# Attention over sixteen batches: the per-engine loop written out, every wait on a constant, no dummy semaphore updates

## The chip, the core and the metric

One core of one Trainium2 chip runs the whole program in one launch. The metric is the device time of one execution in microseconds (us), taken as the median of several. The kernel before was timed at 1350.51, 1351.77 and 1354.05 us, so the median is 1351.77 us.

The engines are named as in the profile: PE (TensorE matmul), PEld (TensorE weight load), DVE (VectorE), ACT (ScalarE), POOL (GpSimd) and SP (SyncE, which only issues DMAs here). A name with a q, such as PEldq or SPq, is the instruction queue of that engine, where waits, branches and DMA issues are recorded.

## The reference

Two layers, each an attention beside a mixture of experts, on 16 batches of 256 tokens with 128 channels and 16 heads. Layer 0 is differential attention (two score maps, a head norm), layer 1 has a sliding window of 128 keys.

```python
x = L0_attn_x
xn = _layernorm(x, axis=-1)
s = _L0_attn_ref(xn, ...)     # att = softmax(q1 k1) - lam * softmax(q2 k2); y = att @ v, normed per head; y @ c_w
g = _silu(_L0_ffn_ref(xn, ...))   # top 2 of 8 experts
x = x + s * g
xn = _layernorm(x, axis=-1)
s = _L1_attn_ref(xn, ...)     # softmax over the last 128 keys, positions before the start count with score 0
g = _silu(_L1_ffn_ref(xn, ...))
x = x + s * g
```

## The kernel before

Each layer is four stages one after the other: layer norm, router, experts, attention. The change is in `build_attention`, which is called once for layer 0 (`A` = 2 score maps, 12 units per step) and once for layer 1 (`A` = 1, 6 units per step). There is no scheduler: the order of each engine's instructions is written by hand, and semaphores alone tie the engines together.

Attention is a software pipeline over `step`, from -3 to 17, 21 steps for 16 batches. In a step that has all its parts, batch `step` gets its scores and weighted values, batch `step + 1` its row maxima, batch `step + 3` its projections and its bf16 pieces, and batches `step - 1` and `step - 2` are finished. Each engine walks through the same units `n` of a step. On PE `both_scores` computes, unit by unit, the scores from which the maxima are taken (bank `s_bank`, freed by DVE through `s_free`) and the scores for the exponential (bank `t_bank`, freed by ACT through `t_free`), with lines L1116 (the mask matmuls, first of a unit) and L1117; `weigh` multiplies by the values (L1207, L1210). On ACT `exp` (L1313) empties `t_bank`, and the copies L1352 and L1353 hand the shift over. On DVE `search` (L1424) empties `s_bank`, `negate` (L1434, last of a batch's maxima) makes the shift, `split` (L1406, L1409, L1412) makes the pieces, `divide` (L1466, L1472, L1473) divides by the sums. SP sends the pieces to the stacked tiles with 12 DMAs per batch (L1063). POOL runs the head norm, a chain of small operations.

Three things carry the waits:

- `schedule` writes steps -3 to 1 out, runs steps 2 to 9 as an engine loop (`Fori`, two turns of four steps, on each engine for itself), and writes steps 10 to 17 out. In the loop the step is a register, and each wait value is worked out from it.
- `wait` waits on a semaphore. If it is followed at once by a single instruction, the wait is carried by that instruction.
- `lone_wait` waits and then adds 1 to a semaphore `passed` that nobody reads. It stands as an instruction of its own (L927).

The experts stage has its own loop and its own `lone_wait`, and isn't touched.

Of the kernel before, what the change touches and what calls it, by code (L numbers as in the profile page):

```python
# [761 lines left out]
def build_attention(nc, R, D, layer):  # L762
# [41 lines left out]
    USES = len(NAMES)  # L804

    def has(step, name):

        if not isinstance(step, int):
            return True
# [12 lines left out]
    FIRST_FULL = 2  # L822
    TURNS = (LAST - 2 - FIRST_FULL) // 4

    def maxima_of(step, n):

        batch, m = (step + 1, n + AHEAD) if n + AHEAD < UNITS else (step + 2, n + AHEAD - UNITS)
        if isinstance(batch, int) and not 0 <= batch <= LAST:
            return None
        return batch, m  # L830

    def use(step, name):

        if isinstance(step, int):
            before = sum(has(t, n) for t in range(-3, step) for n in NAMES)
            return before + sum(has(step, n) for n in NAMES[:NAMES.index(name)])
        return step * USES + (use(FIRST_FULL, NAMES[0]) - FIRST_FULL * USES + NAMES.index(name))

    with ExitStack() as ctx:
# [35 lines left out]
        passed = R.passed  # L875
# [39 lines left out]
        def bank_of(step, name):  # L915
            return G[use(step if isinstance(step, int) else FIRST_FULL, name) % 2]
# [27 lines left out]
        def _(pool):  # L944
            def copy_tokens(step, b, p):


                if not isinstance(step, int) or step >= 0:
                    lone_wait(pool, g_full, use(step - 1, "v") + 1)
                nc.gpsimd.tensor_copy(xb[p][:], R.xnT[:, bass.ds(b * SEQ, SEQ)]).then_inc(xb_ready, 1)  # L950

            def head_variance(b):
# [3 lines left out]
                def link(ins):  # L956
                    n[0] += 1
                    ins.then_inc(norm_chain, 1)
                    lone_wait(pool, norm_chain, b * NORM_LINKS + n[0])
# [3 lines left out]
                lone_wait(pool, divided, b * A + A)  # L963
# [12 lines left out]
            def head_norm(b):  # L976
# [3 lines left out]
                def link(ins):  # L980
                    n[0] += 1
                    ins.then_inc(norm_chain, 1)
                    lone_wait(pool, norm_chain, b * NORM_LINKS + n[0])
# [4 lines left out]
                lone_wait(pool, rstd_ready, b + 1)  # L988
# [5 lines left out]
                lone_wait(pool, refined, b + 1)  # L994
                nc.gpsimd.tensor_tensor(out_rows[:].rearrange("p q (h d) -> p (q h) d", d=VD), diff, wide(rstd[:]), ALU.mult).then_inc(rows_ready, 1)

            def fetch_ffn(b):
# [3 lines left out]
                lone_wait(pool, slot_ready, b + 1)  # L1001
# [6 lines left out]
            def mix_ffn(b):  # L1008

                lone_wait(pool, gathered, (b + 1) * (16 * QB * TOPK))  # L1010
# [4 lines left out]
                lone_wait(pool, mix_chain, b * 6 + 4)  # L1015
                for t in range(QB):
                    nc.gpsimd.tensor_tensor(ffn[:, t, :], chosen_y[t][0][:], chosen_y[t][1][:], ALU.add).then_inc(mix_chain, 1)
                lone_wait(pool, mix_chain, b * 6 + 6)
                pool.sem_inc(ffn_ready, 1)

            def gate(step, b):

                tiles = bass.ds(b * QB, QB)
                lone_wait(pool, g_free, use(step, "out") + 1)
                lone_wait(pool, silu_ready, b + 1)
                nc.gpsimd.tensor_tensor(s_rows[:], s_rows[:], silu[:], ALU.mult).then_inc(times_g, 1)  # L1026
                lone_wait(pool, times_g, b + 1)
# [21 lines left out]
            schedule(pool, body)  # L1049

        @block.sync
        def _(sp):
            def fill_stack(b, r):

                pieces = pieces_of[r % 2]
                lone_wait(sp, t_full, (b - 3) * BANKS)
                lone_wait(sp, pieces_ready, b + 1)
# [7 lines left out]
            def fill_shift(b, r):  # L1065
                lone_wait(sp, shift_p_ready, b + 1)
# [4 lines left out]
            def store(b):  # L1071

                lone_wait(sp, gated, b + 1)
# [9 lines left out]
            schedule(sp, body)  # L1083
# [5 lines left out]
        def _(pe):  # L1089
            def general(step, name):  # L1090

                lone_wait(pe, g_free, use(step, name) - 1)
# [79 lines left out]
            def both_scores(step, r, n, i):  # L1172
# [3 lines left out]
                if ahead:  # L1176
# [3 lines left out]
                    lone_wait(pe, s_free, b * BANKS + (2 * m + i - 1))  # L1180
                if now:
# [3 lines left out]
                    lone_wait(pe, t_free, step * BANKS + (2 * n + i - 1))  # L1185
# [6 lines left out]
            def weigh(b, p, g, part):  # L1192

                a, group = divmod(g, 2)
                if part == 0:
                    pe.wait_ge(t_free, b * BANKS + 6 * (g + 1))

                    lone_wait(pe, y_free, b * GROUPS + (g - 1))
# [404 lines left out]
```

## Time and profile before

| | |
|---|---|
| times of three executions | 1350.51, 1351.77, 1354.05 us |
| median | 1351.77 us |
| profiled execution: its span | 1353.5 us (its time outside the span isn't shown) |
| PE busy | 1071.2 us, 79% of the span |
| DVE busy | 809.8 us, 60% |
| ACT busy | 799.8 us, 59% |
| POOL busy | 615.5 us, 45% |
| mean granted TensorE clock | 0.898 of full speed (2.4 GHz) |
| attention, layer 0 | from about 336 to 711 us |
| attention, layer 1 | from about 990 to 1350 us |

The shares are means over stages that differ: in attention of layer 0 PE is busy for 334.45 of 375 us, in attention of layer 1 for 285.42 of 360 us. What a change in a stage is worth is read in that stage, from what ends last there. A full step of layer 0 takes some 28 us, one of layer 1 some 20 us.

### The profile page before, as it was taken

What the parts mean: (1) busy time and instruction counts of PE and PEld (TensorE: products, weight loads), DVE (VectorE), ACT (ScalarE), POOL (GpSimd) and SP (SyncE); (2) the same over time, 40 slices, a digit from 0 to 9 for tenths busy, and PEclk for the clock granted to TensorE, in tenths of its full rate; (3) what the DMA queues carried; (4) which work ended last, traced back from release to release, by engine and by line L of the source; (5) the groups of instructions that cost most, each with busy time, mean ns of one, the idle gap of its engine ahead of it and who ended that gap; (6) DMA issues with size and microseconds to landing.
All of it is one profiled execution on the core that took longest, in us unless ns stands there. A gap on an engine that the chain in (4) does not pass through costs nothing. (4 is left out here: it accounts for less than half of the span.)

```text
span 1353.5 us, 38128 instructions
## 1 busy us (share of the span) xinstructions
PE 1071.2 (79%) x12376; PEld 808.5 (60%) x12376; DVE 809.8 (60%) x1668; ACT 799.8 (59%) x1892; POOL 615.5 (45%) x918
## 2 busy tenths in 40 slices
PE   4359998588999798899987344999857888978885
PEld 3349998355565455556554244999824655655553
DVE  4676664568777577777751357666436664755641
ACT  4845555057777677777776342655514665656663
POOL 6256553023455456555665416655303242444443
PEclk9999999579999899999998555999958898989997
DMA  6402222322332222232200340222212122222210
GB/s 181 113 24 69 70 69 47 93 56 58 85 77 58 58 57 65 67 85 68 57 20 9 94 109 16 71 69 68 55 47 63 44 64 66 55 62 64 52 48 20
DMA packets 144615, 86.43 MB, mean 64 GB/s; under 512 B 16547, under 2 KB 138037, under 8 KB 144469
## 3 DMA queue, kind: packets, MB, share of 16 engines
q1 hardware_dynamic: 135828, 66.72, 18.9%
q0 software_dynamic: 8640, 17.71, 5.6%
q8 instruction: 98, 1.61, 0.5%
q14 instruction: 49, 0.39, 0.1%
HBM read 30.06 MB, written 15.60 MB: 34 GB/s over the span
## 5 line engine op out<-in xcount | busy, mean ns | idle before, releaser
L1424 DVE TENSOR_REDUCE at_maxima<-ps 128x2 f32<-128x512 f32 (+1 forms) x576 | 371.7, 683 | 226.3 <-PE ps L1117 223.9
L1313 ACT ACTIVATE at_probs<-ps 128x512 f32<-128x512 f32 x576 | 320.8, 598 | 108.8 <-PE ps L1117 104.2
L1116 PE MATMUL ps<-tables 64*128 64x256 bf16 (+1 forms) x2304 | 229.6, 260 | 128.9 <-DMA stack<-at_pieces 62.3
L1117 PE MATMUL ps<-stack 62*128 62x256 bf16 (+3 forms) x3072 | 265.6, 255 | 2.4 <-issue 2.4
L717 ACT ACTIVATE ex_hid<-ps,ex_w 128x128 f32<-128x128 f32 x568 | 162.0, 368 | 120.3 <-PE ps L690 111.2
L1116 PEld LDWEIGHTS ps<-tables 64*128 64x128 bf16 x2304 | 91.7, 96 | 229.7 <-issue 193.9
L646 POOL DMA_INDIRECT ex_rows<-xn_rows,ex_ids_now x142 | 143.7, 1012 | 110.4 <-PE ps L681 68.7
L1117 PEld LDWEIGHTS ps<-stack 62*128 62x128 bf16 (+1 forms) x3072 | 167.1, 99 | 13.7 <-issue 2.6
L750 DVE COPY ex_w<-weights 128x1156 f32 x142 | 109.3, 769 | 103.8 <-issue 102.8
L1005 POOL DMA_INDIRECT at_chosen_y<-list_out,at_slot x128 | 130.1, 1017 | 55.3 <-issue 29.0
L690 PE MATMUL ps<-ex_rowsT,ex_w 128*128 128x128 f32 x1136 | 154.8, 281 | 0.0
L701 PE MATMUL ps<-ex_w,ex_hid 128*128 128x128 f32 x1136 | 150.6, 276 | 1.1 <-DVE ex_result L758 1.1
L690 PEld LDWEIGHTS ps<-ex_rowsT,ex_w 128*128 128x128 f32 x1136 | 141.3, 196 | 1.2 <-issue 0.2
L701 PEld LDWEIGHTS ps<-ex_w,ex_hid 128*128 128x128 f32 x1136 | 138.7, 193 | 1.4 <-issue 1.4
L1207 PE MATMUL ps<-at_probs,at_v 128*32 128x256 f32 x1536 | 131.4, 416 | 3.3 <-ACT at_probs L1313 3.3
L1026 POOL TENSOR_TENSOR at_s_rows<-at_s_rows,at_silu 128x256 f32<-128x256 f32 x32 | 23.2, 726 | 183.3 <-ACT at_s_rows L1365 183.3
L950 POOL COPY at_xb<-xnT 128x256 f32<-128x256 f32 (+1 forms) x32 | 15.9, 498 | 155.4 <-PE ps L1108 97.8
L1210 PE MATMUL ps<-at_probs,at_v 128*32 128x128 f32 x1536 | 81.7, 286 | 0.0
L1210 PEld LDWEIGHTS ps<-at_probs,at_v 128*32 128x32 f32 x1536 | 52.7, 117 | 38.3 <-issue 8.8
L1098 PE MATMUL ps<-xnT,wqk 128*128 128x256 f32 (+1 forms) x192 | 63.6, 449 | 9.6 <-POOL at_v L1034 9.3
L1318 ACT COPY at_weighed_t<-ps 128x512 f32<-128x512 f32 x96 | 56.7, 591 | 14.7 <-PE ps L1210 12.2
L1218 PE MATMUL ps<-ident,at_weighed_t 128*128 128x128 f32 x384 | 63.7, 291 | 0.1
(188 smaller groups left out, 1504.2 us busy)
## 6 DMA issues: line engine op xcount, KB each, us to landing
stack<-at_pieces SPq DMA_DIRECT2D x192, 128.0 KB, 2.7
stack<-at_pieces SPq DMA_DIRECT2D x192, 64.0 KB
list_out<-ex_result SPq DMA_DIRECT2D x142, 64.0 KB, 1.5
weights<-in_L_w SPq DMA_DIRECT2D x4, 1024.0 KB, 5.6
weights<-in_L_w SPq DMA_DIRECT2D x16, 256.0 KB, 6.6
xn_rows<-xn SPq DMA_DIRECT2D x8, 512.0 KB, 3.3
ex_rows<-xn_rows,ex_ids_now POOLq DMA_INDIRECT x142, 2.6
x<-in_L_attn_x SPq DMA_DIRECT2D x4, 512.0 KB, 6.1
```

What stands on the lines that cost most here:

```text
L646: nc.gpsimd.indirect_dma_start(rows[q][:], None, D["xn_rows"], bass.IndirectOffsetOnAxis(ids[:, q:q + 1], 0)).then_inc(loaded[q], 16)
L690: last = nc.tensor.matmul(hid_ps[q % 2][:, hb * P:(hb + 1) * P], w[q][:, W1 + hb * P:W1 + (hb + 1) * P], rowsT[q % 2][:], start=True, stop ...
L701: last = nc.tensor.matmul(out_ps[q % 2][:, 0:C], hid[q % 2][:, hb, :], w[q][:, W2 + hb * C:W2 + (hb + 1) * C], start=(hb == 0), stop=(hb = ...
L717: last = nc.scalar.activation(hid[q % 2][:, hb, :], hid_ps[q % 2][:, hb * P:(hb + 1) * P], gelu, bias=w[q][:, B1 + hb:B1 + hb + 1])
L750: nc.vector.tensor_copy(w[q][:], weights[:, bass.ds(e, 1), :].rearrange("p o w -> p (o w)"))
L1005: nc.gpsimd.indirect_dma_start(chosen_y[t][k][:], None, D["list_out"], bass.IndirectOffsetOnAxis(slot[:, i:i + 1], 0)).then_inc(gathered, 16)
L1116: return nc.tensor.matmul(fine(bank, j), R.eye[tile, j, :], mask[tile], start=(j == 0), stop=True, skip_group_check=(j > 0))
L1117: return nc.tensor.matmul(bank[:, j - 2, :], left(j - 2)[tile], right(j - 2)[tile], start=False, stop=True, skip_group_check=True)
L1207: nc.tensor.matmul(strip, v[p][:, 0, h, :], pr[:, part, at:at + SEQ], start=True, stop=False)
L1210: last = nc.tensor.matmul(strip[:, P:SEQ], v[p][:, 1, h, :], pr[:, 2, at:at + P], start=False, stop=True)
L1313: nc.scalar.activation(probs[:, (n // 3) % 2, n % 3, i * 512:(i + 1) * 512], t_bank[i], ACT.Exp, scale=SCALE).then_inc(t_free, 1)
L1424: nc.vector.tensor_reduce(by_half[:, h0:h0 + heads, a], s_bank[i].rearrange("p (m k) -> p m k", k=P * (late + 1)), AX.X, ALU.max).then_inc ...
```

## The change

Only `build_attention` is touched. `schedule` writes all 21 steps out, so `step` is always a number; every wait value becomes a constant, and the register branches of `has`, `use`, `maxima_of` and `bank_of` go. All `lone_wait` become `wait`, and the semaphore `passed` is no longer updated in attention. The work instructions, their order on each engine and the values waited for stay. What is new is how waits are carried: the wait written last before an instruction is carried by that instruction. If others are written ahead of it, one instruction without an update carries one or two of them.

```diff
     def has(step, name):
 
-        if not isinstance(step, int):
-            return True
         if name.startswith("qk"):
...
-    FIRST_FULL = 2
-    TURNS = (LAST - 2 - FIRST_FULL) // 4
-
...
     def use(step, name):
 
-        if isinstance(step, int):
-            before = sum(has(t, n) for t in range(-3, step) for n in NAMES)
-            return before + sum(has(step, n) for n in NAMES[:NAMES.index(name)])
-        return step * USES + (use(FIRST_FULL, NAMES[0]) - FIRST_FULL * USES + NAMES.index(name))
+        before = sum(has(t, n) for t in range(-3, step) for n in NAMES)
+        return before + sum(has(step, n) for n in NAMES[:NAMES.index(name)])
...
-        passed = R.passed
...
         def wait(eng, s, value):
 
-            if not (isinstance(value, int) and value <= 0):
+            if value > 0:
                 eng.wait_ge(s, value)
 
-        def lone_wait(eng, s, value):
-
-            if not (isinstance(value, int) and value <= 0):
-                eng.wait_ge(s, value)
-                eng.sem_inc(passed, 1)
-
-        def schedule(eng, body):
-
-            for step in range(-3, FIRST_FULL):
-                body(step, step % 4)
-            with eng.Fori(0, TURNS) as j:
-                for r in range(4):
-                    body(j * 4 + (FIRST_FULL + r), (FIRST_FULL + r) % 4)
-            for step in range(FIRST_FULL + 4 * TURNS, LAST + 3):
+        def schedule(body):
+
+            for step in range(-3, LAST + 3):
                 body(step, step % 4)
...
                     if m == 0 and i == 0:
                         pe.wait_ge(stacked, b * LOADS + LOADS)
-                    lone_wait(pe, s_free, b * BANKS + (2 * m + i - 1))
+                    wait(pe, s_free, b * BANKS + (2 * m + i - 1))
                 if now:
                     if n == 0 and i == 0:
 
                         pe.wait_ge(shift_in, step * SHIFTS + SHIFTS)
-                    lone_wait(pe, t_free, step * BANKS + (2 * n + i - 1))
+                    wait(pe, t_free, step * BANKS + (2 * n + i - 1))
...
                 if n % 3 == 0:
 
-                    lone_wait(act, weighed, b * (2 * GROUPS) + 2 * (n // 3 - 1))
+                    wait(act, weighed, b * (2 * GROUPS) + 2 * (n // 3 - 1))
...
                     link(nc.vector.reciprocal(rsum, w[:, :, :, VD]))
                     if a == 0:
 
-                        lone_wait(dve, norm_chain, b * NORM_LINKS - (NORM_LINKS - 1))
+                        wait(dve, norm_chain, b * NORM_LINKS - (NORM_LINKS - 1))
                     else:
-                        lone_wait(dve, rows_ready, b)
+                        wait(dve, rows_ready, b)
```

All other `lone_wait` of the five engines (on POOL the links of the head norm, on SP those ahead of the DMAs) change in the same way, and the line numbers of `build_attention` move up by about 20 (L1116 becomes L1096, L1424 becomes L1404, L1473 becomes L1453).

On PE, in layer 0, at the end of the looped steps. The tables hold the mask, the stack the pieces. In the kernel before, the branch goes back to the loop's first unit or falls through to step 10; both begin with the rows that follow here. All the waits named ahead of a unit are instructions of their own.

```order
L1117 MATMUL ps<-stack 128x128 x3
L933 REGISTER_ALU
L933 COMPARE_AND_BRANCH
L1116 MATMUL ps<-tables 128x2x64 [waits at0_s_free,at0_shift_in,at0_t_free]
L1116 MATMUL ps<-tables 128x2x64 x3
L1117 MATMUL ps<-stack 128x256 x4
L1116 MATMUL ps<-tables 128x2x64 [waits at0_s_free,at0_t_free]
L1116 MATMUL ps<-tables 128x2x64 x3
```

On PE, at the same place in the changed kernel:

```order
L1097 MATMUL ps<-stack 128x128 x3
L1096 MATMUL ps<-tables 128x2x64 [waits at0_t_free,at0_shift_in,at0_s_free]
L1096 MATMUL ps<-tables 128x2x64 x3
L1097 MATMUL ps<-stack 128x256 x4
L1096 MATMUL ps<-tables 128x2x64 [waits at0_t_free,at0_s_free]
L1096 MATMUL ps<-tables 128x2x64 x3
```

The register operation and the branch are gone; of each unit's waits `s_free` is now carried by its first matmul, and one instruction ahead of it carries the rest.

On DVE, around the division of layer 0, in the kernel before:

```order
L1466 RECIPROCAL at_rsum<-at_weighed_q 128x32 [waits at0_g_free]
L1472 TENSOR_TENSOR at_rsum<-at_rsum,lam 128x32 [waits at0_div_chain,at0_rows_ready]
L1473 TENSOR_TENSOR at_y<-at_weighed_q,at_rsum 128x512 [waits at0_div_chain]
L1424 TENSOR_REDUCE at_maxima<-ps 128x2 [waits at0_s_full] x4
L1451 TENSOR_TENSOR at_silu<-at_silu,at_ffn 128x256 [waits at0_silu_exp]
```

On DVE, at the same place in the changed kernel:

```order
L1446 RECIPROCAL at_rsum<-at_weighed_q 128x32 [waits at0_g_free]
L1452 TENSOR_TENSOR at_rsum<-at_rsum,lam 128x32 [waits at0_rows_ready,at0_div_chain]
L1453 TENSOR_TENSOR at_y<-at_weighed_q,at_rsum 128x512 [waits at0_div_chain]
L1404 TENSOR_REDUCE at_maxima<-ps 128x2 [waits at0_s_full] x4
L1431 TENSOR_TENSOR at_silu<-at_silu,at_ffn 128x256 [waits at0_silu_exp]
```

No instruction has moved: the wait for the reciprocal (`div_chain`), which was an instruction of its own, is now carried by the operation that needs it, and the wait for the rows stands ahead of it.

## Rows read from the trace of the kernel before

**Rows 1.** The page's first part: busy time of each engine over the span.

```profile
PE 1071.2 (79%) x12376; PEld 808.5 (60%) x12376; DVE 809.8 (60%) x1668; ACT 799.8 (59%) x1892; POOL 615.5 (45%) x918
```

**Rows 2.** Windows, layer 0: start:end, width, busy by engine, granted clock, DMA share, GB/s.

```profile
442.11:477.83 35.72, 28.19 (x395) 17.97 (x394) 21.16 (x35) 22.36 (x47) 16.20 (x27) 0.90 0.22 56
477.83:563.07 85.24, 76.95 (x1183) 50.31 (x1182) 62.93 (x106) 66.20 (x139) 48.06 (x79) 1.00 0.27 68
563.07:648.35 85.28, 76.84 (x1183) 50.40 (x1182) 62.89 (x105) 66.31 (x139) 48.90 (x79) 1.00 0.27 68
```

**Rows 3.** Windows, layer 1 (PE, PEld, DVE, ACT, POOL, then the clock).

```profile
1058.33:1137.16 78.83, 66.60 (x833) 45.64 (x832) 49.02 (x101) 49.94 (x116) 35.11 (x56) 0.94 0.24 62
1137.16:1159.62 22.46, 17.92 (x209) 11.86 (x208) 12.36 (x27) 12.49 (x29) 8.14 (x14) 0.85 0.19 50
1220.46:1282.00 61.54, 50.84 (x627) 34.70 (x628) 36.40 (x76) 37.40 (x87) 27.71 (x42) 0.92 0.23 60
```

**Rows 4.** Timeline of DVE, the shift of layer 0: start, length, line, operation.

```profile
442.11 0.19 DVE L1434 TENSOR_SCALAR at_shift<-at_maxima 128x64 f32<-128x64 f32 x1
```

**Rows 5.** Timeline of PE behind the loop's branch: brackets hold the idle before.

```profile
454.69 0.29 PE L1116 MATMUL ps<-tables 64*128 64x128 bf16 x4 [3.32 <-issue]
458.00 0.39 PE L1117 MATMUL ps<-stack 64*128 64x256 bf16 x1 [2.35 <-issue]
...
1141.03 0.61 PE L1116 MATMUL ps<-tables 64*128 64x256 bf16 x4 [3.81 <-issue]
```

**Rows 6.** The loop's branches (L933): count, shortest/mean/longest in ns, first to last.

```profile
L933 PEldq COMPARE_BRANCH  x4: 79/1790/4888, 450.5 to 1218.8; - x4
...
L933 DVEq COMPARE_BRANCH  x4: 50/56/74, 453.0 to 1219.2; - x4
```

**Rows 7.** Timelines of DVE and PEld: two reduces, and the load that waits.

```profile
629.17 1.27 DVE L1424 TENSOR_REDUCE at_maxima<-ps 128x2 f32<-128x512 f32 x2
...
630.11 0.14 PEld L1116 LDWEIGHTS ps<-tables 64*128 64x128 bf16 x4 [0.92 <-issue]
```

**Rows 8.** The same two engines in the layer norm, where one carried wait stands.

```profile
769.96 1.23 DVE L218 TENSOR_TENSOR xn<-xn,ln_rstd 128x1024 f32<-128x1024 f32 x1
...
771.24 0.51 PEld L292 LDWEIGHTS ps<-ident,xn 128*128 128x128 f32 x3 [14.45 <-DVE xn L218]
```

**Rows 9.** Timeline of PEld: a score unit of layer 0 (idle before in brackets).

```profile
604.29 0.14 PEld L1116 LDWEIGHTS ps<-tables 64*128 64x128 bf16 x4 [0.26 <-issue]
```

**Rows 10.** Timeline of DVE: the division of layer 0.

```profile
613.54 0.19 DVE L1472 TENSOR_TENSOR at_rsum<-at_rsum,lam 128x32 f32<-128x32 f32 x1 [0.18 <-DVE at_rsum L1466]
613.77 0.69 DVE L1473 TENSOR_TENSOR at_y<-at_weighed_q,at_rsum 128x512 f32<-128x512 f32 x1
```

**Rows 11.** Windows in the second half of a step of layer 0.

```profile
624.41:627.82 3.41, 2.46 (x44) 1.35 (x36) 3.41 (x6) 1.99 (x6) 2.70 (x5) 1.00 0.18 48
627.82:631.23 3.41, 2.55 (x48) 1.75 (x48) 3.23 (x6) 2.56 (x5) 2.75 (x4) 1.00 0.17 41
```

**Rows 12.** The chain of waits in one step of layer 1: start, length, what.

```profile
1229.14 2.05 DMA stack<-at_pieces
1231.19 0.29 issue
...
1235.14 0.02 issue
1235.16 0.03 ACT at_shift_t L1352
```

**Rows 13.** Windows in that step of layer 1.

```profile
1227.85:1231.27 3.42, 0.91 (x6) 0.56 (x5) 1.88 (x6) 1.60 (x5) 3.00 (x8) 1.00 0.34 89
1231.27:1234.68 3.41, 3.20 (x36) 2.10 (x36) 1.38 (x2) 1.19 (x2) 1.99 (x4) 0.50 0.13 35
```

**Rows 14.** Timeline of PE: an unexplained idle away from any branch.

```profile
607.74 0.40 PE L1116 MATMUL ps<-tables 64*128 64x256 bf16 x4 [0.49 <-issue]
```

**Rows 15.** Timeline of POOL at the end of layer 0's attention.

```profile
708.11 0.25 POOL L990 TENSOR_TENSOR at_stat<-at_stat,at_rstd 128x32 f32<-128x32 f32 x1 [0.18 <-POOL at_stat L989]
```

More of the change, by code:

```diff
@@ L820, in has @@
         return 0 <= step <= LAST
-    FIRST_FULL = 2
-    TURNS = (LAST - 2 - FIRST_FULL) // 4
     def maxima_of(step, n):
         batch, m = (step + 1, n + AHEAD) if n + AHEAD < UNITS else (step + 2, n + AHEAD - UNITS)
-        if isinstance(batch, int) and not 0 <= batch <= LAST:
+        if not 0 <= batch <= LAST:
             return None
@@ L945, in copy_tokens @@
             def copy_tokens(step, b, p):
-                if not isinstance(step, int) or step >= 0:
-                    lone_wait(pool, g_full, use(step - 1, "v") + 1)
+                if step >= 0:
+                    wait(pool, g_full, use(step - 1, "v") + 1)
                 nc.gpsimd.tensor_copy(xb[p][:], R.xnT[:, bass.ds(b * SEQ, SEQ)]).then_inc(xb_ready, 1)
@@ L1023, in gate @@
                 tiles = bass.ds(b * QB, QB)
-                lone_wait(pool, g_free, use(step, "out") + 1)
-                lone_wait(pool, silu_ready, b + 1)
+                wait(pool, g_free, use(step, "out") + 1)
+                wait(pool, silu_ready, b + 1)
                 nc.gpsimd.tensor_tensor(s_rows[:], s_rows[:], silu[:], ALU.mult).then_inc(times_g, 1)
-                lone_wait(pool, times_g, b + 1)
+                wait(pool, times_g, b + 1)
                 nc.gpsimd.tensor_tensor(R.x[:, tiles, :], R.x[:, tiles, :], s_rows[:], ALU.add).then_inc(gated, 1)
@@ L1055, in fill_stack @@
                 pieces = pieces_of[r % 2]
-                lone_wait(sp, t_full, (b - 3) * BANKS)
-                lone_wait(sp, pieces_ready, b + 1)
+                wait(sp, t_full, (b - 3) * BANKS)
+                wait(sp, pieces_ready, b + 1)
                 for j in (0, 4, 1, 5, 2, 3):
@@ L1090, in general @@
             def general(step, name):
-                lone_wait(pe, g_free, use(step, name) - 1)
+                wait(pe, g_free, use(step, name) - 1)
                 return bank_of(step, name)
@@ L1238, in project_out @@
                 bank = general(step, "out")
-                lone_wait(pe, g_free, use(step, "rows") + 1)
+                wait(pe, g_free, use(step, "rows") + 1)
                 for qb in range(QB):
@@ L1288, in copy_qk @@
                 if i == 0:
-                    lone_wait(act, pieces_ready, b)
-                    lone_wait(act, stacked, (b - 1) * LOADS)
+                    wait(act, pieces_ready, b)
+                    wait(act, stacked, (b - 1) * LOADS)
                 bank = bank_of(step, f"qk{i}")
@@ L1301, in copy_v @@
             def copy_v(step, p):
-                lone_wait(act, weighed, step * (2 * GROUPS))
+                wait(act, weighed, step * (2 * GROUPS))
                 act.wait_ge(g_full, use(step, "v") + 1)
@@ L1347, in copy_shift @@
             def copy_shift(step, r, b):
-                lone_wait(act, shift_in, b * SHIFTS)
+                wait(act, shift_in, b * SHIFTS)
                 act.wait_ge(g_full, use(step, "shift") + 1)
```

49 lines of the change are left out of this document (24 added, 25 removed).

## The prediction, made before the change was timed

> **What bounds the kernel now.** The page's first part comes first: PE is the busiest engine, yet idle for a fifth of the span [rows 1]. Such a mean decides nothing, so the windows come next, cut at the marks that each step of an attention stage leaves once. In layer 0 the mark is the start of the shift on DVE (L1434) [rows 4]. There three looped steps take 85.24 us and three written-out steps 85.28 us, 28.4 us each; only the step that holds the loop's turn takes 35.72 us [rows 2]. So a looped step's register work costs nothing that can be seen; the turn does. In a step PE is busy 76.84/3 = 25.6 us and idle 2.8 us.
>
> Cut at the start of the last piece (L1412), layer 1 shows the same pattern less cleanly: four looped steps take 78.83 us (19.7 each), the one with the turn 22.46 us, three written-out ones 61.54 us (20.5 each) [rows 3]. The granted clock goes along: 0.94, 0.85 and 0.92 of 2.4 GHz.
>
> Then the timelines inside a step. In layer 0 the first half of a step goes at PE's pace. In the second half DVE does: it is busy 3.41 of 3.41 and 3.23 of 3.41 us, PE 2.46 and 2.55 [rows 11]. In layer 1 the chain of waits goes from DVE's last piece through twelve SP issues, a landing of 2.05 us and half-clock score units to ACT's shift copies, and back to DVE [rows 12, 13]. The chain of waits also shows which short gaps lie on the path: the places where a waiting engine starts late although its releaser is done.
>
> **The change part by part.** The sum is made against the profiled span of 1353.5 us. It lies 1.7 us above the median of 1351.8 us; the time of that execution beyond its span isn't shown. I take the saving off the median.
>
> *The loop turn of layer 0.* The step with the turn takes 35.72 us, its neighbours 85.24/3 = 28.4 [rows 2]: 7.3 us. Behind the turn PE stands idle for 3.32 and 2.35 us with no releaser [rows 5]; the rest goes with the lower clock of that window (0.90). PE's four branches average 1790 ns and reach 4888, DVE's stay at 50 to 74 [rows 6], so PE's queue alone stalls. The branch goes, and with it **7.3 us**.
>
> A page speaks against this term. The Trainium skill, Advanced Engine Details and Errata, section Control Flow Timing, puts a compare-and-branch at about 108 ns. By that the turns of both layers would be worth some 0.2 us, and the sum would be 10 us smaller. DVE's branches agree in size; PE's longest, 4888 ns, does not, and the measurement decides.
>
> *The loop turn of layer 1.* 22.46 - 19.7 = **2.7 us** against looped steps [rows 3], with PE idle 3.81 us behind the branch [rows 5]. Against written-out steps it would be 2.0.
>
> *Two waits ahead of a score unit in layer 0.* Now both waits, `s_free` and `t_free`, stand as instructions of their own. A pair of reduces takes 1.27 us from 629.17 on. The first of them, whose bank PE reuses, is done after half of that, at about 629.83, and the weight load behind it starts at 630.11 [rows 7]: 0.26 to 0.3 us, of which I take 0.27. Where one wait is carried by the load itself, it starts at 771.24 behind an end at 769.96 + 1.23 = 771.19: 0.05 us [rows 8]. So the two instructions cost 0.22 us, 0.11 each. After the change `s_free`, which comes last in the DVE-bound half and at its end, is the carried one and saves all of it; where `t_free` comes last, half stays. In a step I find three units where PE would otherwise go on at once: the load of 604.29, with 0.26 us idle before it [rows 9], and two like it near 613.4 and 615.3. I put them at 0.2, 0.1 and 0.13 us. All other units start on work that is already waited for, or in the DVE-bound half, where an earlier PE only waits for DVE.
>
> *DVE's division in layer 0.* The multiplication L1472 starts 0.18 us after the reciprocal, behind a stand-alone wait; L1473, with its wait carried, starts 0.04 us after L1472 (613.54 + 0.19 to 613.77) [rows 10]. DVE sets the pace there [rows 11], and the later of the two divisions falls into that half: 0.14 us.
>
> Together 0.2 + 0.1 + 0.13 + 0.14 = 0.57 us in each of some 15 steps with all these parts: **8.5 us**. The low bound is 0.2 us a step, 3 us, if the division and half of one unit count; the high one is all of PE's idle time, 2.8 us a step, 42 us. I stay near the low end, since the idle rows that have a releaser are waits for work.
>
> *Layer 1, per step.* From the landing of the stack to the first score unit 0.29 us pass [rows 12], behind three waits of which `stacked` comes last. Now all three stand alone; after the change `stacked` is the carried one, and some 0.05 are left: 0.24 saved. Against it stands ACT's shift copy L1352. Its wait for PE (`g_full`) is carried now and costs 0.02 us [rows 12]; after the change `shift_in` is written last and carried, and `g_full` stands alone ahead of it: 0.1 us, by the 0.11 above. Left: 0.15 us x 15 = **2.3 us**, between -1.5 and 3.6.
>
> *The same exchange elsewhere.* ACT's `exp` at every third unit now carries `t_full`, which comes late, and will have it stand alone: 4 a step x 0.1 us x 15 = 6 us of loss in layer 0 if all lay on the path. Cover: in the DVE-bound half ACT is busy only 1.99 and 2.56 of 3.41 us [rows 11]. DVE's first `search` of a batch likewise. I take 0 for both. If the cover fails, 6 us go.
>
> *POOL and SP.* Each link of the head norm pays 0.18 us for its lone wait [rows 15], and would pay some 0.1 less. In the steady state POOL is ahead, and SP's waits end long before its DMAs are due in layer 0. Both count in the last two steps of each stage, where the links are the path: about ten links each in layer 0 and fewer in layer 1, **2.0 us**, from 0 to 3.
>
> *Clock and code.* Each written-out step of layer 1 holds a stretch of 3.41 us at half clock, behind one in which PE was busy for 0.91 of 3.42 us [rows 13]. If the eight looped steps become like the written-out ones, 8 x (20.5 - 19.7) = 6.4 us are lost; if all become like the looped ones, about as much is won. I take 0 and keep both ends. Straight code may have stalls of its own: PE's idle of 0.49 us without a releaser stands in straight code [rows 14]. But straight steps, with it in them, take the same 28.4 us.
>
> Sum: 7.3 + 2.7 + 8.5 + 2.3 + 2.0 = 22.8 us. The span would be 1330.7 us, the median 1351.8 - 22.8 = **1329 us**.
>
> **The rivals.**
>
> *PE's queue binds everywhere.* By the two programs, PE has 1000 wait instructions in layer 0's attention before and 543 after, 457 fewer. At 0.11 us that is 50 us; PE's idle time caps it at 42 instead of my 8.5, so 1329 - 33.5 = about 1296 us, and 1296 to 1320 in between. Against it: by the program a looped step carries some 33 register operations more on PE than a straight one, and both take the same time [rows 2]. Chance 0.14.
>
> *The short gaps are absorbed.* In layer 0 DVE's half sets the step, and a PE that starts 0.2 us earlier waits 0.2 us longer; in layer 1 the DMAs do. Then only the turns and the ends are left: 7.3 + 2.7 + 2.0 = 12 us, 1340 us (1337 to 1346). For it: DVE is saturated in rows 11. Against it: the units of rows 9 come right after DVE's half, when DVE waits for PE. Chance 0.16.
>
> *The stalls of the turns move.* PE's stall isn't the branch itself but instructions that come late, and straight code that is longer pays for it elsewhere: 10 us stay, 1339 us. For it: rows 14. It is also where the price of Control Flow Timing (Trainium skill) would lead. Against it: straight and looped steps take the same. Chance 0.06.
>
> *Both of these.* Within 4 us of now, about 1350. Chance 0.06.
>
> *Slower: the clock.* With PE's work pulled together and its idle time in the DVE-bound half grown, every step of layer 0 gets a half-clock stretch like that of layer 1 [rows 13]: 3.41/2 = 1.7 us x 15 = 25.6 us, with 6.4 us in layer 1. That is 1329 + 32 = 1361 us. It decides from about twelve such steps on: (22.8 + 4 - 6.4)/1.7. Against it: in that half PE is busy for 2.46 of 3.41 us at a granted clock of 1.00 [rows 11], far above the 0.91 of 3.42 that stands ahead of the dip. Chance 0.06.
>
> **How the numbers follow.** My forecast, 1329 us (1320 to 1337 with the bounds of the small terms), has 0.52. Range for 8 in 10: the forecast's own, the two rivals near 1340, and the nearer half of the one below, 1312 to 1344 us. About 0.3%, 4 us, is what a measurement of this kernel can tell from no change. Faster by more: 0.52 + 0.14 + 0.16 + 0.06 = 0.88; within: 0.06; slower: 0.06.
>
> **What the profile after would show.** The marks of L1434 (then L1414) at even distances with no step of 35 us, near 27.8 us; if they stay at 28.4, the gaps were absorbed. No branch on the queues between 336 and 711 us, no idle of over 1 us without a releaser on PE there; if one appears, the stalls moved. The load behind a reduce at 0.05 us in place of 0.27. The second division operation 0.04 us behind the reciprocal. In layer 1, steps of 19.5 to 20.5 us with a clock of 0.92 to 0.94. I am wrong if PE's wait instructions turn out to be the pace of the first half (steps well under 27 us), or if the clock of layer 0 falls below 1.00.

## The result, and the profile after

The changed kernel takes **1309.4 us** (median of four runs, 1307.2 to 1309.5), the kernel before on the same chip 1352.3 us. The ratio is 0.9677, 95% interval [0.9659, 0.9696]: 43 us or 3.2% faster. I had predicted 1329 us, in a range from 1312 to 1344. The direction was right, the size was half of what it is, and the time lies below the range.

The two profiled spans, 1353.5 and 1307.6 us, differ by 45.9 us. I cut both at the same marks: in layer 0 the starts of the 16 shifts on DVE (L1434, now L1414), in layer 1 the starts of the 16 last pieces (L1412, now L1392). Between the first and the last mark lie 15 steps; "end" is what follows, up to POOL's last addition of the layer. All in us, worked out from the timelines.

| | before | after | gain | predicted |
|---|---|---|---|---|
| layer 0, 15 steps | 423.9 | 398.6 | 25.3 | 7.3 + 8.5 |
| layer 0, end | 58.7 | 51.7 | 7.0 | 2.0 for both ends |
| layer 1, 15 steps | 296.5 | 287.1 | 9.4 | 2.7 + 2.3 |
| layer 1, end | 66.0 | 60.6 | 5.3 | in the 2.0 above |
| all else | 508.5 | 509.6 | -1.1 | 0 |

So nothing that I forecast failed to come; three of the terms were far too small. First the views of the kernel after. The page's first part, busy time of each engine over the span:

```profile
PE 1049.6 (80%) x12376; PEld 793.9 (61%) x12376; DVE 807.5 (62%) x1668; ACT 797.0 (61%) x1892; POOL 628.5 (48%) x918
```

The windows of the kernel after, layer 0, three steps each, cut at the shift's marks (width, then PE, PEld, DVE, ACT, POOL busy, clock, DMA share, GB/s). They answer to [rows 2]:

```profile
462.17:543.86 81.69, 75.00 (x1183) 49.08 (x1182) 62.74 (x106) 65.62 (x139) 53.32 (x79) 1.00 0.28 71
543.86:625.53 81.67, 74.97 (x1183) 49.05 (x1182) 62.72 (x106) 65.62 (x139) 53.32 (x79) 1.00 0.28 71
```

A step takes 81.69/3 = 27.23 us, where the kernel before took 28.4 and I expected 27.8. The step of 35.72 us is gone: all full steps lie between 27.22 and 27.24 us. PE's busy time fell by 0.6 us a step, its idle time from 2.8 to 2.2.

The same for layer 1, four and three steps. They answer to [rows 3]:

```profile
1024.55:1104.38 79.83, 66.45 (x838) 44.72 (x834) 48.85 (x102) 49.80 (x117) 33.27 (x57) 0.94 0.23 60
1162.80:1222.73 59.93, 51.02 (x630) 33.97 (x626) 36.82 (x77) 37.61 (x88) 25.39 (x43) 0.91 0.23 61
```

A step is 20.0 us, between the looped 19.7 and the written-out 20.5 of before. The granted clock is what it was.

The short gaps, from the timelines of DVE and PEld in the kernel after, answer to [rows 7] and [rows 10]:

```profile
580.13 1.27 DVE L1404 TENSOR_REDUCE at_maxima<-ps 128x2 f32<-128x512 f32 x2
...
580.85 0.11 PEld L1096 LDWEIGHTS ps<-tables 64*128 64x128 bf16 x4 [0.95 <-DVE at_maxima L1404]
...
591.61 0.34 DVE L1446 RECIPROCAL at_rsum<-at_weighed_q 128x32 f32<-128x32 f32 x1
591.99 0.19 DVE L1452 TENSOR_TENSOR at_rsum<-at_rsum,lam 128x32 f32<-128x32 f32 x1
```

The first reduce of the pair is done at about 580.8, the load follows within 0.05 to 0.1 us where it took 0.27. The second operation of the division starts 0.04 us after the reciprocal, where it took 0.18. Both gaps are what I had forecast. The chain of waits of layer 1 after, which answers to [rows 12]:

```profile
1112.42 2.05 DMA stack<-at_pieces
1114.47 0.05 issue
...
1117.58 0.02 issue
1117.61 0.02 ACTq L1330
1117.62 0.04 issue
1117.66 0.36 ACT at_shift_t L1332
```

From the landing to PE 0.05 us in place of 0.29, and from PE to ACT's shift copy 0.08 in place of 0.02: a loss where the late wait is now the stand-alone one, near the 0.1 predicted.

One sentence of the section on the change has it the wrong way round, and so has the prediction in one place. The wait that an instruction carries is the one written *first* ahead of it, as the rows of order there show: `s_free` is written ahead of `t_free` and is the carried one, `div_chain` ahead of `norm_chain`, `shift_in` ahead of `g_full`. The terms were worked out with the right waits.

### The profile page after: what moved, and what is told of

It is laid out like the page before. It is cut to its first block and busy times, and to the rows that moved or that the text cites. A ratio compares the mean times of both kernels' runs of the same rounds, so it can differ in the third digit from the quotient of the medians.

```text
span 1307.6 us, 34785 instructions
## 1 busy us (share of the span) xinstructions
PE 1049.6 (80%) x12376; PEld 793.9 (61%) x12376; DVE 807.5 (62%) x1668; ACT 797.0 (61%) x1892; POOL 628.5 (48%) x918
## 5 line engine op out<-in xcount | busy, mean ns | idle before, releaser
L1404 DVE TENSOR_REDUCE at_maxima<-ps 128x2 f32<-128x512 f32 (+1 forms) x576 | 370.4, 682 | 196.4 <-PE ps L1097 193.9
L1293 ACT ACTIVATE at_probs<-ps 128x512 f32<-128x512 f32 x576 | 316.4, 597 | 88.0 <-PE ps L1097 78.6
L1096 PE MATMUL ps<-tables 64*128 64x256 bf16 (+1 forms) x2304 | 225.2, 258 | 111.1 <-DMA stack<-at_pieces 62.8
L1097 PE MATMUL ps<-stack 62*128 62x256 bf16 (+3 forms) x3072 | 254.4, 251 | 0.0
L1096 PEld LDWEIGHTS ps<-tables 64*128 64x128 bf16 x2304 | 86.9, 95 | 209.8 <-DVE at_maxima L1404 98.6
L1097 PEld LDWEIGHTS ps<-stack 62*128 62x128 bf16 (+1 forms) x3072 | 160.1, 98 | 11.5
L985 POOL DMA_INDIRECT at_chosen_y<-list_out,at_slot x128 | 138.3, 1080 | 41.2 <-issue 29.0
L1187 PE MATMUL ps<-at_probs,at_v 128*32 128x256 f32 x1536 | 127.1, 403 | 3.0 <-ACT at_probs L1293 3.0
L930 POOL COPY at_xb<-xnT 128x256 f32<-128x256 f32 x32 | 14.0, 437 | 164.0 <-PE ps L1088 107.8
L1078 PE MATMUL ps<-xnT,wqk 128*128 128x256 f32 x192 | 64.0, 452 | 9.7 <-POOL at_v L1014 9.6
```

What stands on the lines that cost most here:

```text
L985: nc.gpsimd.indirect_dma_start(chosen_y[t][k][:], None, D["list_out"], bass.IndirectOffsetOnAxis(slot[:, i:i + 1], 0)).then_inc(gathered, 16)
L1096: return nc.tensor.matmul(fine(bank, j), R.eye[tile, j, :], mask[tile], start=(j == 0), stop=True, skip_group_check=(j > 0))
L1097: return nc.tensor.matmul(bank[:, j - 2, :], left(j - 2)[tile], right(j - 2)[tile], start=False, stop=True, skip_group_check=True)
L1187: nc.tensor.matmul(strip, v[p][:, 0, h, :], pr[:, part, at:at + SEQ], start=True, stop=False)
L1293: nc.scalar.activation(probs[:, (n // 3) % 2, n % 3, i * 512:(i + 1) * 512], t_bank[i], ACT.Exp, scale=SCALE).then_inc(t_free, 1)
L1404: nc.vector.tensor_reduce(by_half[:, h0:h0 + heads, a], s_bank[i].rearrange("p (m k) -> p m k", k=P * (late + 1)), AX.X, ALU.max).then_inc ...
```

## The experiments

The runs were made on several occasions, and the kernel before moved between 1352.3 and 1355.4 us. So I compare by ratio, and give each time as ratio x 1352.3. The steps and ends are those of the one profiled execution of each kernel.

| kernel | ratio [95%] | us | layer 0: full step | its end | layer 1: 15 steps | its end |
|---|---|---|---|---|---|---|
| before | 1 | 1352 | 28.3 (loop turn 35.7) | 58.7 | 296.5 | 66.0 |
| written out, all dummies | 0.9927 [0.9905, 0.9948] | 1342 | 28.23 | 58.8 | 296.0 | 66.3 |
| dummies on PE | 0.9835 [0.9800, 0.9870] | 1330 | 27.97 | 51.1 | 288.6 | 61.5 |
| dummies on DVE, ACT | 0.9735 [0.9713, 0.9757] | 1316 | 27.51 | 51.7 | 293.0 | 65.0 |
| dummies on POOL, SP | 0.9835 [0.9809, 0.9860] | 1330 | 27.93 | 59.3 | 297.4 | 65.5 |
| dummies on POOL | 0.9831 [0.9812, 0.9850] | 1329 | 27.93 | 59.4 | 293.9 | 61.9 |
| dummies on PE, DVE, ACT | 0.9890 [0.9860, 0.9920] | 1337 | 28.24 | 54.9 | 293.3 | 62.2 |
| changed kernel | 0.9677 [0.9659, 0.9696] | 1309 | 27.23 | 51.7 | 287.1 | 60.6 |

### The loop alone

All steps written out, and every changed wait still with its dummy update:

```diff
         def wait(eng, s, value):
             if value > 0:
                 eng.wait_ge(s, value)
+        def lone_wait(eng, s, value):
+            if value > 0:
+                eng.wait_ge(s, value)
+                eng.sem_inc(R.passed, 1)
```

> All 21 steps written out as in the changed kernel, but each of the 35 waits that changed keeps its dummy update of `passed`, so it stands as an instruction of its own. Late-start theory (each stand-alone wait that comes last delays the next instruction, on every engine): only the two loop turns are won, 7.3 + 2.7 us, so 1352 - 10 = 1342 us, with steps of 28.4 us in layer 0. Loop theory (the loops carry nearly all of the 43 us): 1309 to 1316 us, steps near 27.3 us. Moved-stall theory: PE idles without a releaser for over 1 us appear in the written-out steps, 1346 to 1352 us.

Measured: 10 us gained, interval 7 to 13. That is the late-start theory's number, and the loop theory falls: three quarters of the gain are not the loop's. The moved-stall theory falls too: PE's longest idle without a releaser in layer 0 is 0.5 us. The 15 steps of layer 0 take 417.1 us in place of 423.9: 6.9 us, my 7.3. In layer 1 only 0.5 of my 2.7 shows in this execution. Three of the full steps are 0.4 to 0.8 us longer than 28.23; no row of the trace says why. Three steps of layer 0 in one window of this kernel, one of the longer ones among them, 85.09 us in all:

```profile
357.00:442.09 85.09, 77.21 (x1183) 50.34 (x1182) 62.78 (x106) 66.19 (x139) 49.37 (x79) 1.00 0.27 68
```

### Dummy updates on some of the engines

The same `lone_wait`, used on PE alone (5 places in the code), on DVE and ACT (13), and on POOL and SP (17). For example on PE:

```diff
-                    wait(pe, s_free, b * BANKS + (2 * m + i - 1))
+                    lone_wait(pe, s_free, b * BANKS + (2 * m + i - 1))
```

> The changed kernel, with the dummy updates back on PE alone (5 places in the code). Late-start theory: PE's waits carry about half of what is not the turns, so 1309 + 15 = 1324 us, steps of layer 0 near 27.8 us. PE-queue theory (PE's wait instructions alone set the pace): as slow as with all dummies, 1309 + 30 = 1339 us. Loop theory: 1309 to 1312 us.

> The changed kernel, with the dummy updates back on DVE and ACT alone (13 places). Late-start theory: the division gap of 0.14 us per step comes back and ACT's copies and exponentials start some 0.1 us later at each link, 1309 + 8 = 1317 us. PE-queue theory and loop theory: within 3 us of 1309.

> The changed kernel, with the dummy updates back on POOL and SP alone (17 places). Late-start theory: nothing in the steady steps of layer 0, the POOL chains at the two ends and the DMA issues of layer 1 pay, 1309 + 6 = 1315 us. PE-queue theory and loop theory: within 3 us of 1309.

Measured: +21, +8 and +21 us against the changed kernel. The second is what I expected, the first lies between two theories, and the third is a plain miss: I had given POOL and SP 6 us. The theory that PE's queue alone sets the pace falls, because POOL and SP cost as much without any dummy on PE.

The three costs sum up to 50 us, though all dummies together cost only 33 (1342 - 1309). So they are not additive. The waits of PE in the run with dummies on POOL and SP, five steps of layer 0 (who waited for whom: us in total, times, longest), show a wait that neither the kernel before nor the changed one has there:

```profile
PE ps L1102 <- DVE at_maxima L1410: 6.9, 10, 0.8
PE ps L1212 <- POOL at_out_rows L981: 3.5, 5, 0.7
PE ps L1102 <- ACT at_probs L1299: 2.2, 5, 0.4
```

The same view of the changed kernel, five steps:

```profile
PE ps L1096 <- DVE at_maxima L1404: 6.9, 10, 0.8
PE ps L1096 <- ACT at_probs L1293: 2.2, 5, 0.4
```

PE waits 0.7 us in each step for POOL's normed rows, and the step is 27.93 - 27.23 = 0.70 us longer. PE's other waits are the same.

Where the other dummies cost their time I worked out from PE's timelines, by the start of each matmul behind the mark of its step. The dummies on PE delay it at three places, by 0.26, 0.25 and 0.23 us, some 5.9, 17 and 21.5 us behind the mark. Those on DVE and ACT delay it at two, by 0.14 us each, some 12.7 and 22.8 us behind it, each after one of DVE's two divisions.

### POOL alone, and POOL and SP without

Two kernels: `lone_wait` on POOL alone, and `lone_wait` on PE, DVE and ACT, so that POOL and SP are clean.

```diff
-                wait(pool, slot_ready, b + 1)
+                lone_wait(pool, slot_ready, b + 1)
```

> The changed kernel, with the dummy updates back on POOL alone (SP stays without). If POOL's chain from DVE's division to PE's turn of the rows is what cost the 21 us of the run with POOL and SP: 1330 us, steps of 27.9 us in layer 0, a tail of 59 us there. If SP's waits ahead of its DMAs did: within 4 us of 1309, steps of 27.2 us.

> The steps written out, POOL and SP without dummy updates, PE, DVE and ACT with them. Parallel chains (the cycle through PE and DVE and the cycle through POOL each have a length, and the longer one sets the step): the steps of layer 0 stay near 28.1 us, as with all dummies, and only the tails gain, 7 us in layer 0 and up to 5 in layer 1: 1342 - 11 = 1331 us. Additive costs (each engine's dummies cost what they cost, whatever the others do): steps of 28.2 - 0.7 = 27.5 us and 1342 - 21 = 1321 us.

Measured: POOL alone costs the same as POOL and SP in all of layer 0, step and end to the tenth. SP's dummies cost nothing there. Whether they cost something in layer 1 (297.4 against 293.9 us in one execution each) stays open; in the whole time, 1330 against 1329 us, nothing of it is seen.

The second run decides between parallel and additive. With POOL and SP clean the full step stays at 28.24 us, as with all dummies (28.23); an additive cost would have made it 27.5. PE's dummies and those of DVE and ACT do add up: 27.97 - 27.23 = 0.74 and 27.51 - 27.23 = 0.28 make 1.02, and 28.24 - 27.23 = 1.01. So layer 0 holds **two chains side by side**: one through PE and DVE (ACT's dummies cost nothing of their own that shows in a step), one from DVE's division through POOL's head norm to PE's turn of the rows. The longer one sets the step. In the time the parallel case forecast 1331 and the additive one 1321; it is 1337 (interval 1333 to 1341).

How far apart the two chains are shows in the end of DVE's division, POOL's last operation behind it, and PE's first matmul that needs POOL's rows, from the timelines of before:

```profile
585.04 0.69 DVE L1473 TENSOR_TENSOR at_y<-at_weighed_q,at_rsum 128x512 f32<-128x512 f32 x1
...
600.79 1.06 POOL L995 TENSOR_TENSOR at_out_rows<-at_y,at_rstd 128x512 f32<-128x512 f32 x1 [0.18 <-POOL at_rstd L993]
...
603.22 0.66 PE L1226 MATMUL ps<-ident,at_out_rows 128*128 128x128 f32 x4
```

and from those of the run with dummies on POOL and SP:

```profile
542.57 0.69 DVE L1459 TENSOR_TENSOR at_y<-at_weighed_q,at_rsum 128x512 f32<-128x512 f32 x1
...
556.29 1.59 POOL L975 TENSOR_TENSOR at_stat<-at_stat,at_rstd 128x32 f32<-128x32 f32 x1
...
559.34 1.53 POOL L981 TENSOR_TENSOR at_out_rows<-at_y,at_rstd 128x512 f32<-128x512 f32 x1 [0.18 <-POOL at_rstd L979]
...
561.02 0.63 PE L1212 MATMUL ps<-ident,at_out_rows 128*128 128x128 f32 x4 [0.70 <-POOL at_out_rows L981]
```

Before, POOL is done at 601.85 and PE comes at 603.22: 1.37 us to spare. That is more than the 1.0 us a step that the other chain gained, and still it was used up. From the end of the division to PE's turn, without PE's wait, it is 17.49 us before and 17.06 in the run, only 0.43 less. But POOL's part of it, with the same dummies, grew from 16.12 to 17.61 us, because several of its operations take longer there; the last section shows what DVE does beside them.

### POOL's dummies at the ends alone

`lone_wait` on POOL, with the update only from step 15 on (`LONE[0]` holds the step, `LAST` is 15).

```diff
                 eng.wait_ge(s, value)
-                eng.sem_inc(R.passed, 1)
+                if LONE[0] >= LAST:
+                    eng.sem_inc(R.passed, 1)
```

> The changed kernel, with POOL's dummy updates back only from step 15 on, in both layers. If the end of a stage is a chain through POOL's links: the full steps stay at 27.23 us, the tail of layer 0 goes from 51.7 back to some 58 us, that of layer 1 up by 0 to 2, 1309 + 7 = 1316 us. If the tail pays for what the steps before it left behind: within 2 us of 1309.

Measured: ratio 0.9740 [0.9720, 0.9761], 1317 us, 8 more than the changed kernel. The full steps stay at 27.23 us and the end of layer 0 grows from 51.7 to 56.4 us: 4.7 of the 7.7 us that all POOL dummies cost there. So the end is a chain through POOL's links. I expected 58 us; the last shift lies in step 14, whose links stayed clean here. In layer 1 the profile has 4.2 us more than that of the changed kernel, where I expected 0 to 2. But 3.1 of them lie in the 15 steps, which end in step 12, ahead of any dummy of that layer. So two single profiles can differ by some 3 us in layer 1 through none of the layer's waits.

The links are not all of it. The end of layer 0 in the kernel before and in the changed one, the same work, where the clock differs (windows):

```profile
722.70:733.20 10.50, 10.13 (x88) 5.39 (x88) 0.00 (x0) 6.30 (x13) 7.20 (x14) 0.51 0.10 27
...
697.30:704.50 7.20, 5.82 (x84) 3.61 (x80) 1.04 (x2) 6.35 (x14) 5.65 (x11) 1.00 0.14 39
```

At half clock PE was busy for 10.13 us, at full clock for 5.82 with nearly the same matmuls (88 and 84). What PE did earlier in each end, from the timelines of PE before and after:

```profile
710.49 0.66 PE L1226 MATMUL ps<-ident,at_out_rows 128*128 128x128 f32 x4 [1.34 <-POOL at_out_rows L995]
...
684.29 0.63 PE L1206 MATMUL ps<-ident,at_out_rows 128*128 128x128 f32 x4 [0.37 <-POOL at_out_rows L975]
```

It waited 1.34 us for POOL's rows before and 0.37 after; a half-clock stretch of some 10 us follows about 12 us later in the one and not in the other. Over most kernels the half-clock time in this end goes with POOL's dummies: 26.5 us before, 24.6 and 21.3 with dummies on POOL, 14.6 after, 15.3 and 15.5 with dummies on PE or on DVE and ACT. But with dummies on PE, DVE and ACT it is 24.7 us, and the end takes 54.9. That run shows the same stretch without a wait for POOL's rows (timeline of PE, then a window):

```profile
701.27 0.66 PE L1212 MATMUL ps<-ident,at_out_rows 128*128 128x128 f32 x4
...
712.90:723.10 10.20, 9.79 (x88) 5.20 (x88) 0.00 (x0) 6.04 (x13) 7.64 (x15) 0.50 0.11 27
```

So the wait of 1.34 us isn't what brought the clock down 12 us later in the kernel before; in both kernels PE waits 0.57 us for ACT just ahead of the stretch, but it waits 0.56 us there with dummies on DVE and ACT too, where the clock stays full. What brings it stays open. The longer waits look different: in the three kernels with dummies on POOL, each of the five waits of 1.77 to 1.81 us for POOL's rows is followed within 0.7 us by 3.4 us at half clock. That the one causes the other is an inference; no run held one fixed and moved the other.

### Is there more to gain on PE and ACT?

On PE the two waits of a unit apart, each ahead of the matmul that needs it, so that both are carried; and then also the order of the waits turned round on the other engines, so that the late one is the carried one.

```diff
-                    wait(pe, s_free, b * BANKS + (2 * m + i - 1))
...
-                    wait(pe, t_free, step * BANKS + (2 * n + i - 1))
                 for j in range(6):
                     if ahead:
...
+                        if j == 0:
+                            wait(pe, s_free, b * BANKS + (2 * m + i - 1))
                         scores_for_max(j, r + 1 if n + AHEAD < UNITS else r + 2, m, i)
                     if now:
...
+                        if j == 0:
+                            wait(pe, t_free, step * BANKS + (2 * n + i - 1))
                         scores(j, r, n, i)
```

> The changed kernel, with the two waits of a score unit on PE placed ahead of the matmul that needs each: `s_free` ahead of the unit's first matmul into the maxima's bank, `t_free` ahead of its first into the exponential's bank. Both are then carried, and no stand-alone wait is left in the units. If PE's chain is still on the path in layer 0: steps of 27.0 us in place of 27.23, 1309 - 4 = 1305 us. If POOL's chain is the path now: 27.2 us steps, within 2 us of 1309.

> As the run with the waits apart, and on ACT, DVE, PE, SP and POOL the two or three waits ahead of one instruction are written in the other order, so that the one that comes last in the trace (PE's result for ACT and DVE, the pieces for SP, POOL's rows for PE) is carried and the other stands alone. If each such place costs 0.1 us on the path: steps of layer 0 near 26.8 us and of layer 1 some 0.2 us shorter, 1309 - 10 = 1299 us. If they are covered: as the run with the waits apart.

Measured: ratios 0.9678 [0.9660, 0.9696] and 0.9681 [0.9663, 0.9699], no difference from the changed kernel, and full steps of 27.22 to 27.24 us in both. My 4 and 10 us did not come. The stand-alone wait for `t_free` comes early, and ACT's stand-alone waits (the 6 us I had left as a risk) are covered. It isn't POOL's chain that holds the step here: in both the changed kernel and the first of these two, POOL's rows are ready 1.2 us before PE turns them.

### One of DVE's operations on ACT

The cast of the second piece, 0.67 us of DVE per step in layer 0, made by ACT; in the first kernel the third piece comes one unit later, which puts it behind a division on DVE, in the second where it was.

```diff
-        SPLIT = {8: (0,), 9: (1,), 10: (2,)}
+        SPLIT = {8: (0,), 9: (1,), 11: (2,)}
...
+                    if layer == 0 and has(step, "split") and 1 in SPLIT.get(n, ()):
+                        act.wait_ge(split_chain, (step + SPLIT_AHEAD) * 2 + 1)
+                        nc.scalar.copy(pieces_of[(r + SPLIT_AHEAD) % 2][:, 1], whole[:]).then_inc(split_chain, 1)
...
                 elif part == 1:
+                    if layer == 0:
+                        return
```

> The changed kernel, with the second piece of layer 0 (the cast of 128x1024 numbers to bf16, 0.67 us of DVE in each step) made on ACT at unit 9, and the third piece on DVE one unit later. If DVE's second half sets the step of 27.23 us now: up to 0.67 us less, 26.6 us, 1309 - 9 = 1300 us. If POOL's chain sets it: its operation beside the cast falls from 1.07 to 0.3 us, and the step with it. If ACT's queue becomes late: 27.3 us or more, 1310 us and above.

> As the run before, with the third piece left at unit 10 on DVE. If DVE has to wait for ACT's cast there, the 0.67 us are lost again: 27.2 us or more per step, 1309 us; if the cast is done in time: 26.6 us, 1300 us.

Measured: ratios 0.9753 [0.9728, 0.9778] and 0.9721 [0.9693, 0.9750], steps of 27.93 and 27.39 us, so 10 and 6 us slower than the changed kernel. By the number the case "ACT's queue becomes late" came in both. PE's waits, five steps of the first and then of the second kernel, bear it out for the first alone:

```profile
PE ps L1096 <- DVE at_maxima L1409: 7.2, 10, 0.8
PE ps L1096 <- ACT at_probs L1293: 4.4, 10, 0.4
...
PE ps L1096 <- DVE at_maxima L1409: 7.7, 10, 0.9
PE ps L1096 <- ACT at_probs L1293: 2.2, 5, 0.4
```

In the first PE waits 0.44 us a step longer for ACT than in the changed kernel (4.4 against 2.2 us in five steps), of the 0.70 us that its step is longer. In the second it waits for ACT as long as in the changed kernel, and 0.16 us a step longer for DVE (7.7 against 6.9), which is what its step is longer. There DVE won nothing: beside POOL's last operation of the head norm the third piece takes 1.89 us instead of 1.20, which eats the 0.67 us of the cast.

```profile
551.63 1.06 POOL L975 TENSOR_TENSOR at_out_rows<-at_y,at_rstd 128x512 f32<-128x512 f32 x1
...
551.88 1.89 DVE L1397 TENSOR_TENSOR at_pieces<-at_whole,at_pieces 128x1024 bf16<-128x1024 f32 x1
```

So neither run says whether a shorter half of DVE would shorten the step of 27.23 us. By the dummies' runs that step is held by a chain through PE and DVE; no run found a link of it whose shortening helps. The changed kernel stays the fastest.

## Why the prediction was wrong

The direction and the mechanism hold: waits that stand alone and come last delay the next instruction, and the loop turns stall PE. The step that failed is the sizing of three terms of the sum. The waits in layer 0's steps were put at 8.5 us and measured 18.5 (417.1 to 398.6), those in layer 1's steps at 2.3 and measured 8.9 (296.0 to 287.1), the ends at 2.0 and measured 12.3; the loops were right with 10.

- **The loop turns: right.** Together 10 us by the sum, 10 (7 to 13) measured by the run with the loop alone. In the profile 6.9 of layer 0's 7.3 us show, but only 0.5 of layer 1's 2.7, so that the sum comes out to the microsecond is in part luck. By an estimate from the figure of the Trainium skill (Advanced Engine Details and Errata, Control Flow Timing) it would have been 0.2 us; on PE the measurement speaks against it.
- **The waits in a step of layer 0: right in kind, half in size.** I had 0.57 us a step, it is 1.0 (28.23 to 27.23). PE's waits do count at three places, but cost 0.74 us, about 0.25 each, and not 0.43: the whole gap of some 0.22 of [rows 7, 8] counts, where I scaled two of them down. And of the places that I named only the unit near 613.4 is one; the start of the other two, 604.29 and 615.3, moves with the dummies on DVE and ACT alone, by 0.14 us each, as those of the two divisions. I let one of the divisions count, where both do: 0.28 and not 0.14.
- **"In the steady state POOL is ahead": true of both kernels, but no reason to put its waits at nothing.** It had 1.37 us to spare before and has 1.23 after. Had POOL's waits stayed as they were, the step would have stopped at 27.93 us, above the 27.8 that I forecast. This did not cost me in the sum, because they went too. But it made me look for POOL's gain at the ends only, and there I summed link by link.
- **The ends: 12.3 us in place of 2.0.** In layer 0 it is 7.0 us. POOL's dummies alone bring 7.7 back, but those on PE, DVE and ACT together bring 3.2 back without POOL's, so it isn't POOL's alone. Between 3 and 4 us of it is PE's work at full instead of half clock (10.50 against 7.20 us in the windows above), the rest the links. I took the bound of 3 us from the links and gave no bound for the clock there, though I did so for the steps. In layer 1 it is 5.3 us; over the eight kernels of the table the end is 60.6 to 62.2 us or 65.0 to 66.3, and the half-clock time in it is 10 to 13 us in the first group and 16 to 18 in the second (three of the later kernels, with 62.0 to 64.0 us at 16 to 17 us, lie between). Which wait decides that isn't settled.
- **Layer 1's steps: 9.4 in place of 5.0.** Without the loop's 0.5 it is 8.9 us, where I had 2.3. The two gaps of [rows 12] moved as forecast, 0.24 won and 0.06 lost, 2.7 us in 15 steps. The rest goes along with the clock: half-clock time within the 15 steps is 78.5 us before, 72.3 after and 86.1 with dummies on POOL and SP, for 296.5, 287.1 and 297.4 us. By an estimate, 6.2 us less at half clock are some 3 us less of PE's time; what the other 3 are isn't shown. Single profiles differ by as much through no wait of the layer, so one of each kernel can't say which wait brings it.
- **The rivals.** Absorbed gaps, moved stalls and no change all fell: the step is 27.23 us, and PE has no idle time over 0.25 us without a releaser left in layer 0 from the second full step on. The clock of layer 0's full steps stayed at 1.00, against the slower case. "PE's queue binds everywhere" gave 1296 to 1320 us, which holds the result, but not by its mechanism: taking the last stand-alone waits out of the score units changed nothing, and POOL's dummies cost as much as PE's.
- **The range.** Its low end of 1312 was the nearer half of the rival below; the forecast's own bounds ended at 1320. That three small terms may all be too low together, and that the time at half clock may fall along with the waits, should have widened it downwards. Of the 42 us that I listed as the bound by PE's idle time, 18 were real.

## What to carry to other kernels

A wait is worth its gap only on the longest chain, so list the chains that run side by side and read the slack of each (when its last operation ends, when its reader starts) before summing savings engine by engine: here the 21 us of POOL and the 21 us of PE were in part the same. Such a slack isn't fixed: 1.37 us were used up by a change of 1.0 us, because POOL's chain itself became longer. In the fill and drain of a pipeline the links of a serial engine are the path, and each gap there counts; whether it is paid a second time through the matrix engine's clock isn't settled here. An update on a semaphore that nobody reads isn't free: it keeps a wait from being carried by the instruction that follows. No run separates what the wait's standing alone costs from what its update costs.

## What the runs showed of the hardware

I had not expected how DVE stretches POOL's operations. POOL's rows of the changed kernel, in one step of layer 0:

```profile
547.59 2.08 POOL L985 DMA_INDIRECT at_chosen_y<-list_out,at_slot  x1 [0.30 <-issue]
549.68 1.07 POOL L969 TENSOR_TENSOR at_stat<-at_stat,at_rstd 128x32 f32<-128x32 f32 x1
...
551.47 1.61 POOL L973 TENSOR_TENSOR at_rstd<-at_rstd,at_stat 128x32 f32<-128x32 f32 x1
```

and what DVE does beside them:

```profile
547.64 1.21 DVE L1386 TENSOR_TENSOR at_whole<-at_whole,at_pieces 128x1024 f32<-128x1024 f32 x1
...
549.97 0.67 DVE L1389 CAST at_pieces<-at_whole 128x1024 bf16<-128x1024 f32 x1
...
551.77 1.20 DVE L1392 TENSOR_TENSOR at_pieces<-at_whole,at_pieces 128x1024 bf16<-128x1024 f32 x1
```

The same operations in the run where ACT makes the cast and the third piece starts at 551.88:

```profile
548.21 2.09 POOL L985 DMA_INDIRECT at_chosen_y<-list_out,at_slot  x1 [0.30 <-issue]
550.33 0.26 POOL L969 TENSOR_TENSOR at_stat<-at_stat,at_rstd 128x32 f32<-128x32 f32 x1
...
551.30 0.25 POOL L973 TENSOR_TENSOR at_rstd<-at_rstd,at_stat 128x32 f32<-128x32 f32 x1
```

A multiplication of 128x32 numbers takes 0.25 us by itself and 1.07 to 1.61 us beside one of these three DVE operations; the last of the four indirect DMA issues takes 2.08 us beside one and 0.94 otherwise. Each of the two multiplications ends 0.11 us behind the DVE operation beside it (550.75 behind 550.64, 553.08 behind 552.97). They make POOL's chain, from its first operation behind the division to its rows, 15.7 us long in the changed kernel and 13.5 in the run with the cast on ACT. That is why POOL's busy time rose though its work is the same (615.5 to 628.5 us): more of its operations fall beside DVE's pieces. With dummies on PE they fall elsewhere, and the chain, with POOL's waits as in the changed kernel, takes 13.6 us. In the run with dummies on POOL and SP the multiplication of 1.59 us and the last operation of 1.53 us, shown with the two chains above, ran beside DVE's third piece and its division, and take 0.25 and 1.06 us by themselves; such operations turned POOL's slack into a wait. It works the other way too: the third piece of 1.89 us, shown with the cast on ACT, ran beside POOL's last operation. The Trainium skill, SBUF — State Buffer, section SBUF: two separate sides, says that DVE and GpSimd share one pair of ports, which a DVE operation in a two-port mode or with two SBUF inputs holds to its end; the rows agree.
